# DMA transposes replaced by TensorE and VectorE turns in an SSM and mixture-of-experts layer

### What is the reference?

```python
z = layer_norm(layernorm(x), ln_in_g, ln_in_b)
x_proj = clip(z @ W_in.T, -5, 5)              # W_in (768, 256)
x_ssm, gate = split(x_proj, 2)                # 384 channels each
h = clip(h * decay + x_t[:, :, None] * B * 0.1, -5, 5)   # scan over 512 tokens
y = clip(einsum('bid,id->bi', h, C), -5, 5)
out = clip((y * tanh(gate)) @ W_out.T, -5, 5) # W_out (256, 384)
x = x + layer_norm(out, ln_out_g, ln_out_b)

r = layernorm(x)
probs = softmax(r @ router_w.T); w, sel = top_k(probs, 2)
h = r @ w1[e].T                               # w1 (8, 1024, 256)
y = h[:, 512:] * silu(h[:, :512])
x = x + sum over the two chosen e of w_e * (y @ w2[e].T)    # w2 (8, 256, 512)
```

### Which lines change?

x: `xhat` in fp32 is turned by TensorE into PSUM (8 transposes of 128x128 a batch), and ScalarE and VectorE write the high and the low fp16 part from there into `xT`. Rows: they are scattered as fp32. A tile of 256 rows is loaded by four DMAs, 32 rows to a block, turned by one VectorE transpose in blocks of 32x32, and split into high and low by ScalarE and VectorE. `w1_t` has its rows in a matching order. Head: x of batches 0 and 1 is loaded among the first DMAs, and statistics, normalisation and turn of batch 0 stand ahead of the grid, among the preparation of W_in. The grid is another one: a new `AT`, expert weights every 8 positions instead of 7, and the first tiles at position 41 + 48 = 89 instead of 18 + 60 = 78. The buffers of turned tiles go from four to three.

```diff
-    WEIGHTS_AT = {"load": 14, "squares": 19, "scale": 22, "low": 24}
-    WEIGHTS_EVERY = 7
-    TILES_IN_STEP = [0, 0, 0, 0, 0, 2, 3, 3, 4, 3, 4, 4, 3, 4, 4, 4, 7, 7, 19]
-    TILES_FROM = 18
+    WEIGHTS_AT = {"load": 20, "squares": 27, "scale": 30, "low": 32}
+    WEIGHTS_EVERY = 8
+    TILES_IN_STEP = [0, 0, 0, 0, 4, 2, 4, 4, 4, 2, 4, 5, 4, 4, 6, 8, 1, 4, 15]
+    TILES_FROM = 41
...
+    TURN_AHEAD, HIGH_AHEAD, LOW_AHEAD = 3, 3, 2
...
+            load_x(0)
+            for dst, given in ((wi[:, :, :], w_in_t.rearrange("(k p) n -> p k n", p=P)), (gin[:, :], g_in),
+                               (bin_[:, :], bias_in)):
+                sp.dma_start(dst, given).then_inc(s_wi, 16)
...
+            load_x(1)
...
-            def turn_x(b):
-                sp.wait_ge(s_xlo, b + 1)
-                if b >= 1:
-                    sp.wait_ge(s_proj, 2 * NC * b)
-                for c in range(CT):
-                    sp.dma_start_transpose(xT[:, :, c * P:(c + 1) * P], xpair[:, c, :]).then_inc(s_xT, 16)
...
+                for q in range(QUADS):
+                    sp.dma_start(xa[i][q * B32:(q + 1) * B32, :, :, :].rearrange("t b k d -> t b (k d)"),
+                                 placed[bass.ds(at, TT), q * KD * B32:(q + 1) * KD * B32].bitcast(F32)
+                                 .rearrange("(b t) w -> t b w", t=B32)).then_inc(s_xa[i], 16)
...
+            def high_x(b, k):
+                act.wait_ge(s_xturn, KD * b + k + 1)
+                act.copy(xT[:, k, :], PG[k][:, :]).then_inc(s_xhi, 1)
...
-                act.copy(r_high[b % 2], r[:]).then_inc(s_rhi, 1)
...
+            def rows_high(j):
+                act.wait_ge(s_turn, j + 1)
+                if j >= XB:
+                    act.wait_ge(s_hid, 2 * (j - XB + 1))
+                act.copy(xt[j % XB][:, 0:KD, :], xtf).then_inc(s_xth, 1)
...
-            def r_low_rows(b):
-                dve.wait_ge(s_rhi, b + 1)
-                dve.tensor_tensor(r_low[b % 2], r[:], r_high[b % 2], ALU.subtract).then_inc(s_rlo, 1)
+            def x_low(b, k):
+                dve.wait_ge(s_xhi, KD * b + k + 1)
+                dve.tensor_tensor(xT[:, KD + k, :], PG[k][:, :], xT[:, k, :], ALU.subtract).then_inc(s_xlo, 1)
...
+            def rows_turned(j):
+                dve.wait_ge(s_xa[j % XA], 16 * QUADS * (j // XA + 1))
...
+                dve.transpose(xtf.rearrange("p k (b t) -> p b k t", t=B32), xa[j % XA][:, :, :, :]).then_inc(s_turn, 1)
+
+            def rows_low(j):
+                dve.wait_ge(s_xth, j + 1)
+                dve.tensor_tensor(xt[j % XB][:, KD:2 * KD, :], xtf, xt[j % XB][:, 0:KD, :],
+                                  ALU.subtract).then_inc(s_xtl, 1)
...
+            def turn_x(b, k):
+                pe.wait_ge(s_xhat, CT * (b + 1))
+                if b >= 1:
+                    pe.wait_ge(s_projc, 2 * NC * b - 1 + k)
+                for c in range(CT):
+                    ins = pe.transpose(PG[k][:, c * P:(c + 1) * P], xhat[:, c, k * P:(k + 1) * P], ident[:])
+                ins.then_inc(s_xturn, 1)
```

More of the change, by code:

```diff
@@ L65, in build @@
     NX = 4
-    XB = 4
+    XB = 3
+    XA = 4
+    B32 = 32
+    QUADS = P // B32
     TB = 4
@@ L120, in thirds_left @@
         return [divmod(t, 3) for t in range(3 * NT - behind, 3 * NT)]
+    TURN_AHEAD, HIGH_AHEAD, LOW_AHEAD = 3, 3, 2
+    turned_with, high_with = {}, {}
+    load_order, load_from = [], 0
+    for j in range(NT):
+        earliest = placed_by[j] * SECTIONS + AT["scatter_2"] + 1
+        turn = max(3 * j - TURN_AHEAD, 0, min(t for t, at in third_at.items() if at >= earliest + 1))
+        high = max(turn, 3 * j - HIGH_AHEAD)
+        low = max(high, 3 * j - LOW_AHEAD)
+        assert low <= 3 * j, j
+        turned_with.setdefault(turn, []).append(("turn", j))
+        turned_with.setdefault(low, []).append(("low", j))
+        high_with.setdefault(high, []).append(j)
+        load_from = max(load_from, third_at[3 * max(0, j - 3)], earliest)
+        load_order.append((load_from, 3 * j, "rows", j))
+        load_order.append((max(load_from, third_at[3 * max(0, j - 1)]), 3 * j + 6, "weights", j))
     load_after = {}
[L123 to L126, removed]
+    for at, _, load, j in sorted(load_order):
+        load_after.setdefault(at, []).append((load, j))
     x_v = x.rearrange("b (c p) d -> b p c d", p=P)
@@ L199, in build @@
         xhat = sb("xhat", [P, CT, D])
-        xpair = sb("xpair", [P, CT, DATA], F16)
         xT = sb("xT", [P, 2 * KD, L], F16)
+        xa = [sb(f"xa{i}", [P, TT // B32, 2, B32]) for i in range(XA)]
         xs = sb("xs", [P, NC, L])
+        wig = xs[:].rearrange("p c l -> p (c l)").rearrange("p (k n) -> p k n", k=KD)
         gate = [sb(f"gate{i}", [P, NC, L]) for i in range(2)]
         o = sb("o", [P, CT, D])
-        r = sb("r", [P, CT, D])
         r_t = sb("r_t", [P, KD, L])
@@ L227, in build @@
         rbuf = [sb(f"rbuf{i}", [P, CT, RW], I32) for i in range(2)]
-        r_pair = [rbuf[i][:, :, 0:D].bitcast(F16) for i in range(2)]
-        r_high = [r_pair[i][:, :, 0:D] for i in range(2)]
-        r_low = [r_pair[i][:, :, D:DATA] for i in range(2)]
+        r = [rbuf[i][:, :, 0:D].bitcast(F32) for i in range(2)]
         r_token = [rbuf[i][:, :, D:D + 1] for i in range(2)]
@@ L261, in build @@
                      for i in range(2)] for n in range(2))
-        xt_cut = [stage[i][:, n, :].bitcast(F16).rearrange("p (k q) -> p k q", k=2 * KI)[:, KI:2 * KI, :]
-                  for i in range(2) for n in range(2)]
-        xt = xt_cut
+        xt = [stage[i][:, n, :].bitcast(F16).rearrange("p (k q) -> p k q", k=2 * KI)[:, KI:2 * KI, :]
+                  for i in range(2) for n in range(2)][0:XB]
+        xtf = stage[1][:, 1, I2 // 2:I2].rearrange("p (k t) -> p k t", k=KD)
         act_tile = stage2[0][:].rearrange("p k d -> p (k d)").rearrange("p (k q) -> p k q", k=KI)
@@ L374, in build @@
         s_tb = [sem(f"s_tb{i}") for i in range(TB)]
-        s_xt = [sem(f"s_xt{i}") for i in range(XB)]
+        s_xa = [sem(f"s_xa{i}") for i in range(XA)]
+        s_turn = sem("s_turn")
+        s_xth = sem("s_xth")
+        s_xtl = sem("s_xtl")
         s_hid = sem("s_hid")
@@ L400, in listed @@
             return 2 * (pass_of[j] + 1)
[L402 removed]
+        SETUP = 16
         @block.sync
@@ L490, in _ @@
                     load_x(b)
-                for b in due("turn_x", at):
-                    turn_x(b)
                 for b in due("store", at):
                     store_out(b)
-                for j in load_after.get(at, ()):
-                    load_tile(j)
+                for load, j in load_after.get(at, ()):
+                    (load_tile if load == "rows" else load_weights)(j)
             for i in range(NX):
@@ L563, in add @@
                         bounds_check=T - 1, oob_is_err=False, compute_op=ALU.add).then_inc(s_add[i], 16)
+            roots(0, 0, s_a_var, s_a_rstd, s_xhat)
             for at in GRID:
+                for b in due("scatter_2", at):
+                    scatter(b, 6, 2)
+                for b in due("scatter_1", at):
+                    scatter(b, 3, 3)
+                for b in due("root_x", at):
+                    roots(b, 0, s_a_var, s_a_rstd, s_xhat)
+                for b in due("root_r", at):
+                    roots(b, 2, s_r_var, s_r_rstd, s_r)
+                for b in due("root_out", at):
+                    roots(b, 1, s_c_var, s_c_rstd, s_norm)
+                for b in due("scatter_0", at):
+                    scatter(b, 0, 3)
                 for b in due("bias", at):
                     add_bias(b)
[L568 to L579, removed]
                 for j, third in thirds(at, 1):
@@ L708, in tile_third @@
                     y_high(j, 1)
+            act.wait_ge(s_wi_gain, KD)
+            act.activation(wih[:], wig, ACT.Square, accum_out=wi_square[:]).then_inc(s_wi_sq, 1)
+            normed_x(0)
+            act.wait_ge(s_setup, 1)
+            act.activation(ssm_u[:, :, :], ssm_t[:, :, :], ACT.Exp).then_inc(s_exp0, 1)
+            act.wait_ge(s_wi_scale, 4)
+            act.activation(wih[:], wig, ACT.Copy, scale=wi_scale[:].bitcast(F32)).then_inc(s_wi_h, 1)
+            high_x(0, 0)
+            high_x(0, 1)
+            act.wait_ge(s_bias_mm, 1)
+            act.copy(pbias[:], m_bias).then_inc(s_biascopy, 1)
             for at in GRID:
@@ L742, in _ @@
                     normed_x(b)
-                for j, third in thirds(at, 1):
-                    tile_third(j, third)
+                for b in due("exponentials", at):
+                    exponentials(b)
+                for b in due("high_x_0", at):
+                    high_x(b, 0)
+                for b in due("high_x_1", at):
+                    high_x(b, 1)
+                for t in thirds_in.get(at, ()):
+                    for j in high_with.get(t, ()):
+                        rows_high(j)
+                    if t >= 1:
+                        tile_third(*divmod(t - 1, 3))
             for j, third in thirds_left(1):
```

(136 more changed lines are left out.)

224 lines of the change are left out of this document (71 added, 153 removed), and 8 rows, old and new, of the table AT.

### What did one profiled run look like?

One profiled execution on the slowest core, in us unless ns is written; L12 is line 12 of the kernel. 1 busy time (PEld: TensorE's weight loads), 2 busy tenths in 40 slices (PEclk: granted clock), 3 DMA queues, 4 the chain that ended last, 5 costly groups with the idle time before them and its releaser, 6 DMA issues.

```text
span 990.6 us, 23587 instructions
## 1 busy us (share of the span) xinstructions
PE 864.9 (87%) x6711; PEld 694.1 (70%) x6711; DVE 631.8 (64%) x1669; ACT 530.8 (54%) x873; POOL 518.1 (52%) x454
## 2 busy tenths in 40 slices
PE   2467467669999999999999999999989997999994
PEld 2234244247788787878787777878878886888883
DVE  3476887878778778777678776775653542334441
ACT  1665756635756656565656656546444443444442
POOL 0112645536577675766677675655364562444333
PEclk9987778779999999999999999999999998999997
DMA  5565446346485664856565665655355566434530
GB/s 177 127 184 135 151 112 184 93 85 143 94 125 124 97 136 78 161 105 108 110 115 129 98 138 83 116 83 97 56 105 78 88 110 129 59 54 64 68 45 1
DMA packets 192728, 105.14 MB, mean 106 GB/s; under 512 B 138208, under 2 KB 186208, under 8 KB 192608
## 3 DMA queue, kind: packets, MB, share of 16 engines
q1 hardware_dynamic: 157568, 60.98, 27.6%
q0 software_dynamic: 35040, 42.63, 26.4%
HBM read 23.11 MB, written 46.88 MB: 71 GB/s over the span
## 4 chain that ended last, share of the span: by engine, by line
PE 48%; DVE 17%; POOL 9%; ACT 9%; issue 8%; DVEq 3%; DMA 2%; SPq 2%; ACTq 1%; POOLq 0%
PE PU L1161 9%; PE HB L1251 7%; PE HB L1252 7%; PE HB L1254 7%; PE HB L1266 4%; PE HB L1270 4%; PE HB L1268 4%; POOL out L560 3%; POOL rstd L541 3%; DVE xs L869 2%; DVE gate L875 2%; DVE stage L1044 2%; DVEq L1039 2%; DVE stats L762 2%; ACT r L604 2%
## 5 line engine op out<-in xcount | busy, mean ns | idle before, releaser
L560 POOL DMA_INDIRECT out<-stage,tb x142 | 231.7, 1632 | 235.9 <-ACT stage L692 188.0
L1251 PE MATMUL HB<-stage,w1h 128*128 128x256 f16 x1136 | 280.3, 274 | 6.7 <-DMA stage<-placed_rows 6.3
L1252 PE MATMUL HB<-stage,w1h 128*128 128x256 f16 x1136 | 280.4, 274 | 0.0
L1044 DVE SCALAR_TENSOR_TENSOR stage<-HB,up_scale,stage 128x512 f32<-128x512 f32 x142 | 106.5, 750 | 201.1 <-ACT stage L675 161.8
L1254 PE MATMUL HB<-stage,w1l 128*128 128x256 f16 x1136 | 217.7, 273 | 0.0
L531 POOL DMA_INDIRECT placed_rows<-rbuf,slot x128 | 167.7, 1310 | 74.8 <-DVE rbuf L1006 39.9
L683 ACT CAST stage<-stage 128x512 f16<-128x512 f32 x142 | 87.6, 617 | 203.3 <-DVE stage L1044 200.2
L541 POOL TENSOR_TENSOR rstd<-var,mhalf 128x4 f32<-128x4 f32 x48 | 76.2, 1588 | 146.6 <-DVE var L773 82.4
L675 ACT ACTIVATE stage<-HB,w_inv 128x512 f32<-128x512 f32 x142 | 97.4, 686 | 98.7 <-PE HB L1254 85.3
L1251 PEld LDWEIGHTS HB<-stage,w1h 128*128 x1136 | 112.5, 99 | 26.0 <-issue 8.6
L1252 PEld LDWEIGHTS HB<-stage,w1h 128*128 x1136 | 111.5, 98 | 17.9
(11 more groups left out here) (172 smaller groups left out, 1211.7 us busy)
## 6 DMA issues: line engine op xcount, KB each, us to landing
xb<-x SPq DMA_DIRECT2D x16, 512.0 KB, 5.1
stage<-w_t SPq DMA_DIRECT2D x8, 1024.0 KB, 6.0
xb<-bout POOLq DMA_DIRECT2D x16, 512.0 KB, 6.2
out<-xb SPq DMA_DIRECT2D x16, 512.0 KB, 3.6
stage<-w_t SPq DMA_DIRECT2D x8, 512.0 KB, 6.5
placed_rows<-pad_row SPq DMA_DIRECT2D x9, 266.0 KB, 5.1
out<-stage,tb POOLq DMA_INDIRECT x142, 3.9
placed_rows<-rbuf,slot POOLq DMA_INDIRECT x128
```

What stands on the lines that cost most here:

```text
L560: pool.indirect_dma_start(out=out_rows, out_offset=bass.IndirectOffsetOnAxis(ap=tb_token[n][:, g, :], axis=0), in_=y_out[i][:, g, :], in_o ...
L1044: dve.scalar_tensor_tensor(out=act_tile[:, cs, :], in0=up_bank(j, h)[:, :].rearrange("p (k q) -> p k q", k=2), scalar=up_scale[:, bass.ds( ...
L1251: pe.matmul(out_ap, w1h[:, k, cols], xt[i][:, k, :], start=(k == 0), stop=False)
L1252: pe.matmul(out_ap, w1h[:, k, cols], xt[i][:, KD + k, :], start=False, stop=False)
```

### How fast was the old version?

| | before |
|---|---|
| time, median of 3 (lowest to highest) | 992.97 us (991.82 to 993.13) |
| profiled execution, its own time | 992.44 us |
| span in the profile | 990.6 us |
| mean granted TensorE clock | 0.953 |
| PE busy | 864.9 us (87%) |
| DVE busy | 631.8 us (64%) |
| ACT busy | 530.8 us (54%) |
| POOL busy | 518.1 us (52%) |

### Faster or slower?

The kernel now needs 1.2% more time.

The changed kernel takes 1005.81 us (median of four, 1001.29 to 1008.67) against 993.05 us before, a ratio of 1.0122 with a 95% interval of 1.0098 to 1.0145: slower. Run again on another occasion it took 1007.51 us, ratio 1.0165 (1.0144 to 1.0187). Its own runs spread by 7 us, those of before by 2 us. The profiled execution took 1001.29 us, with a span of 999.5 us.

What follows compares the result with a forecast made beforehand. TensorE was taken to bound the kernel from 300 us, with nothing full in the first 250 us. 993 - 19 + 19 + 5 - 7 = 991 us, called 985 us for the relieved DMA queues; range 955 to 1012 us.

Steps and rivals of the forecast that it cites:

- The head gets 19 us shorter, and this passes on in full: Head: batch 0's first projection starts at 19 to 20 us instead of 38.58, minus 19 us, as this part is latency bound.
- The steps of the early pipeline shrink from 36 to 31 us, so that the late tile start gains 7 us net: Early pipeline: without four DMA transposes per batch's chain and with sparser weights, five steps give minus 25 us; net minus 7.
- the other way out that the prediction named: Early pipeline: VectorE keeps steps at 36 us, late tile start costs 18 us, kernel 1010 us; slower by over 0.2% 0.32.
- A tile position costs what the grid says (11 positions, some 33 us, about 15 us of them won back): First tiles: 11 positions later at unchanged pace, some 33 us; TensorE wins back about 15 us from earlier batch work.
- TensorE pays 19 us for turning x: TensorE: eight fp32 transposes a batch are 1.7 us; five batches find room, the other eleven pay, plus 19 us.
- VectorE goes to 86 us in 100, and its longer queue costs 5 us: VectorE: tile turns and low parts raise it from 78.42 to about 86 of 100 us; later answers, plus 5 us.
- The DMA queues relieved of transposes give something in the last 300 us: Last 300 us, where TensorE still has gaps: DMA queues without transposes should give some us more, so 985 us.

### Why was the prediction wrong?

It said 985 us, faster; measured were 1005.8 us and, again, 1007.5 us, against 993 us before.

Why the kernel became slower: nothing is gained before the expert tiles fill TensorE, and in the stretch where they do it takes longer. This middle stretch lies between the residuals of batches 5 and 15 and holds the same ten batches and 38 tiles in both kernels. It takes 464.8 us before and 480.3 us after, 483.9 us when the changed kernel ran again.

The larger part of this is the new order of the queues. It places block 2 of the projection at the same position as the copy that frees its PSUM bank, where it stood one position behind, and the output projection one position ahead of the gate, where it stood at the same one. With both moved back by one position the kernel took 998.4 us instead of 1007.5 us on the same chip, and the middle stretch 471.3 instead of 483.9 us. This is 9.1 of the 14.8 us by which the changed kernel was behind on that chip. TensorE had waited 9.6 us at the two places. Such waits alone do not set it apart from the kernel before, in which TensorE waits 6.2 us for the gate. Of the 12.6 us won in the stretch 6.3 us are idle time and 6.3 us are matmuls that ran faster: the granted clock, which had fallen to 0.50 for some 3 us after each of three waits, is 1.00 over the whole stretch.

The 5.7 us left were not taken apart by a run. The profile says where they are: with both moved back TensorE is idle in the middle stretch for as long as in the kernel before (8.1 and 8.3 us) but busy for 463.2 instead of 456.5 us. The new transposes of x, 80 in these ten batches at 0.11 us, are 8.8 us by estimate and would account for that.

Step by step:

- *The head gets 19 us shorter, and this passes on in full.* The first half is right: the first projection starts at 20.16 instead of 38.58 us, and the first residual of a batch at 52.95 instead of 71.05 us. It did not pass on, which belongs to the next step.
- *The steps of the early pipeline shrink from 36 to 31 us, so that the late tile start gains 7 us net.* This is the step that failed: with the head it came out 25 us worse than forecast, more than the whole miss of 21 us. Over the first four steps (residuals 0 to 4) the step is 35.1 us after 37.7 us. The first tile starts at 228.5 instead of 213.0 us, 15.6 us later in spite of the earlier head. At the residual of batch 5 the kernel is 16.4 us ahead with two tiles fewer, which cost 15.6 us at the end by the price of 7.8 us a tile: head and late start together bring 0.8 us, where 26 us had been forecast. The premise was that the four DMA transposes of each batch stand in its chain. In the kernel before, the chain that ended last has no DMA in these four steps; a DMA transpose stands on it for batch 0 alone. The chain of the changed kernel runs in each step from the output projection over two layer norms and the turn of r back to the next output projection, through one PSUM bank (`PU`). Two pieces of the new way of turning x stand on it:

```profile
167.66 0.85 PE PG L1233 x4
179.36 1.20 DVE xT L914 x2
```

The first is half a batch's transposes of x (twice in the four steps, 1.7 us), the second the low part of x on VectorE (four times, 4.8 us). Of the 140.4 us of the four steps some 45 us of the chain are on VectorE and 39 us on TensorE. So the other way out that the prediction named, steps that stay because VectorE sets them (1010 us), came close in its time, and VectorE has a third of the chain; that VectorE alone sets the step is not shown.
- *A tile position costs what the grid says (11 positions, some 33 us, about 15 us of them won back).* No run prices it alone. With the old tile and weight positions the changed kernel took 1035.0 us, with two tiles moved forward 1023.6 us, and the kernel before with the new positions 1094.1 us.
- *TensorE pays 19 us for turning x.* Mis-sized by a factor of two; that turning x costs at all fits the 8.8 us above, though no run shows it. The 0.87 us for four transposes was a row from a stretch at a lowered clock. At full clock a further transpose costs 0.11 us, so 9.7 us for eleven batches. Doing them twice cost 0 to 6 us. Leaving out three of four brought nothing visible, but TensorE then waited longer, perhaps because of an extra wait that this edit needed. That the middle stretch grew by 15.5 us, where 24 us had been forecast for TensorE and VectorE together, is partly luck: two waits and a lower clock that nobody had priced filled the sum up.
- *VectorE goes to 86 us in 100, and its longer queue costs 5 us.* It went to 80.07 us. The cost was not found: with its new tile work all but left out the kernel took 1007.8 us. With the turn doubled it took 1019.7 us, so there is little room beyond.
- *The DMA queues relieved of transposes give something in the last 300 us.* The last stretch needs 5.8 us less than its two extra tiles would cost at 7.8 us each. That price is uncertain there: with two tiles moved out of the last step the stretch became only 5.3 us shorter. Whether the DMA transposes had a part was not tried.
- *What was not looked at:* the order itself. The diff replaces every position of every queue, and the prediction priced only the instructions that come and go.

On ScalarE's table: the Trainium skill, page "ScalarE: Activation LUTs", section "What ACT_TABLE_LOAD costs", gives about 1283 ns for the load and 2.66 us with its drain. The trace agrees on the first figure: ScalarE stood for 5.81 us until a tile's matmuls were done at 314 us, then the load took 1.28 us and the silu behind it 0.69 us, and only then came the copy that TensorE needed. The kernel before has such loads too (26 in its trace, 24 in that of the changed kernel), so they are a link of the wait, and no load has been added.

### What carries over to other kernels?

When a diff changes the order of the queues along with the work, list the waits of the full engine in both traces over the same work, and look at the new ones first: the shares of busy time did not show them. Give such a wait slack in the order and measure; here one position at two places brought 9.1 us. Position numbers alone do not tell, as the output projection at the gate's own position waited 6.2 us in the kernel before and not at all in the changed kernel with slack. Split a stretch into idle and busy time, as a part of the cost can sit in the clock. Count the work done at a common point of both traces before a gain at the head is booked, and look whether the work to be removed stands on the chain at all. Take the price of an instruction from a row at the clock and in the neighbourhood where it will run. Leave the work out as well as doubling it: doubling alone would have blamed VectorE here.

### What did the runs show that was not expected?

- Adding and leaving out are not symmetric: 50 us more VectorE work cost 12 to 14 us, 59 us less brought nothing.
- Four fp32 transposes of 128x128 take 0.60 us at full clock and eight 1.04 us: the 273 ns shown for one is mostly overlap. The Trainium skill, page "TensorE: Matmul & The Clock Gate", section "PE-mode transpose", has about 275 ns for a bf16 transpose in a kernel, which is near the length shown here for fp32, while in a row of them only 0.11 us each is paid.
- A short wait of TensorE can come with a lower granted clock, and that cost as much as the waits did. In the changed kernel's later run TensorE did the router's 16 short matmuls, stood for 0.83 us until the gate was there at 347.44 us, and the clock was 0.50, the lower of its two levels, from 348 to 350 us. Twelve matmuls of the output projection took 4.54 us there and 2.76 us with the slack. It fell at three such waits between the residuals of batches 5 and 15, which makes 0.99 over that stretch; with the slack, and also with the x turns doubled, it is 1.00. A wait does not always bring the clock down: in the kernel before it stayed at 1.00 after one of 1.30 us, behind a tile's matmuls. What decides is open.
- The spread of a kernel's runs changes with small edits: 7 us for the changed kernel in its first runs and 4 us in its later ones, 2 us with the slack, as for the kernel before, 1 us with the x turns doubled, and 12 us with VectorE's tile work left out. Why is open.
